# ScalarE's copy `lift_out` of the memory layer moved from the end of its step to right behind `copy_out`

## What was changed

On ScalarE, `lift_out(k)` goes from the last place of step k to the second, behind `copy_out(k-4)` and ahead of `features(k+1)` and `recall(k-2)`. The function itself and its waits are unchanged, and so is every other engine's program.

```diff
                 for k in range(-1, N + 5):
                     if 0 <= k - 4 < N:
                         copy_out(k - 4)
+                    if 0 <= k < N:
+                        lift_out(k)
                     if k + 1 < N:
                         features(k + 1)
                     if 0 <= k - 2 < N:
                         recall(k - 2)
-                    if 0 <= k < N:
-                        lift_out(k)
```

## What the kernel has to compute

```python
x = x + _L1_attn_b_ref(_layernorm(x), w_qkv, w_out, ln_g, ln_b, mem_beta)
# one segment, all heads; elu1(t) = elu(t) + 1
scores = einsum('bhnd,bhmd->bhnm', q_s, k_s) * SCALE      # q_s, k_s turned by rope
scores = where(mask, scores, -inf)
sdpa = einsum('bhnm,bhmd->bhnd', softmax(scores), v_s)
sq, sk = elu1(qn_s), elu1(kn_s)                           # q, k before rope
mem_out = (sq @ mem) / (sq @ z + 1e-06)
out = beta * mem_out + (1.0 - beta) * sdpa
prev_v = (sk @ mem) / (sk @ z)
mem = mem + sk.T @ (v_s - prev_v);  z = z + sk.sum(axis=2)
```

## Baseline

| | before |
|---|---|
| runs | 3029.38, 3029.48, 3034.1 us; median 3029.48 |
| the profiled execution, its own time | 3021.86 us |
| its span | 3020.1 us |
| busy over the whole span | TensorE 78%, VectorE 60%, ScalarE 47%, GpSimd 27% |
| mean granted TensorE clock | 0.861 |

### Profiler output for the unedited kernel

How to read it: one execution, slowest core, us unless ns; L and a number is a source line. 1 busy time by engine, 2 the same in 40 slices (tenths; PEclk the granted TensorE clock), 3 DMA queues, 4 the chain that set the end, 5 groups by cost and what they waited for, 6 DMA issues and landing times. The chain is left out here.

```text
span 3020.1 us, 81273 instructions
## 1 busy us (share of the span) xinstructions
PE 2353.6 (78%) x31568; PEld 1726.4 (57%) x31568; DVE 1799.7 (60%) x5666; ACT 1420.3 (47%) x3528; POOL 805.1 (27%) x808
## 2 busy tenths in 40 slices
PE   2458985669953799999999986957788888888777
PEld 1238983459951244444444445946666666667677
DVE  4463336653343765566665533357899899999632
ACT  1236653246642254455454453634455555555364
POOL 0006651016641000000000001633344444444245
PEclk9559996759985797899898895979999999999878
DMA  3001120011127020011111001121111111111112
GB/s 115 0 28 43 48 71 25 0 36 49 48 82 221 21 54 17 22 49 30 30 28 32 17 1 37 48 78 41 43 47 45 45 45 45 45 45 46 47 32 88
DMA packets 81517, 139.79 MB, mean 46 GB/s; under 512 B 18484, under 2 KB 37597, under 8 KB 78718
## 3 DMA queue, kind: packets, MB, share of 16 engines
q1 hardware_dynamic: 67326, 106.35, 11.2%
q0 software_dynamic: 13824, 28.34, 3.3%
HBM read 69.69 MB, written 35.18 MB: 35 GB/s over the span
## 5 line engine op out<-in xcount | busy, mean ns | idle before, releaser
L1211 ACT ACTIVATE ca_pt<-ca_ps 128x512 f32<-128x512 f32 (+3 forms) x768 | 352.5, 491 | 411.8 <-PE ca_ps L1298 274.3
L568 PE MATMUL ffn_ps<-ffn_xst,ffn_up_w 128*128 128x128 f32 x3456 | 430.2, 279 | 0.2 <-issue 0.2
L568 PEld LDWEIGHTS ffn_ps<-ffn_xst,ffn_up_w 128*128 128x128 f32 x3456 | 412.0, 196 | 1.2 <-issue 1.2
L682 DVE TENSOR_TENSOR ffn_hid<-ffn_sg,ffn_ps 128x512 f32<-128x512 f32 x216 | 148.6, 688 | 362.9 <-PE ffn_ps L568 360.0
L1410 DVE TENSOR_REDUCE ca_m_far<-ca_ps 128x1 f32<-128x128 f32 (+5 forms) x384 | 238.9, 622 | 160.8 <-PE ca_ps L1274 157.0
L409 POOL MEMSET ffn_later<- 128x128 f32 x4 | 0.8, 206 | 1224.1 <-POOLq L42 1224.1
L1607 POOL TENSOR_TENSOR im_pt_e<-im_pt,im_own 128x512 f32<-128x512 f32 x128 | 162.9, 1273 | 447.8 <-DVE im_pt L1860 447.8
L440 POOL DMA_INDIRECT ffn_xs<-ffn_x,ffn_token_at x216 | 208.9, 967 | 257.0 <-DVE ffn_token_at L665 192.4
L1274 PE MATMUL ca_ps<-ca_stacks 72*128 72x512 bf16 (+3 forms) x768 | 231.7, 369 | 58.0 <-DMA ca_stacks<-scratch_piece 36.4
L1294 PE MATMUL ca_ps<-ca_stacks 75*128 75x512 bf16 (+3 forms) x768 | 258.0, 355 | 6.5 <-ACT ca_pt L1211 3.4
L445 POOL DMA_INDIRECT ffn_y<-ffn_ys,ffn_result_at x216 | 210.3, 974 | 155.9 <-DVE ffn_ys L688 148.9
(11 more groups left out here) (312 smaller groups left out, 4844.7 us busy)
## 6 DMA issues: line engine op xcount, KB each, us to landing
im_mates<-im_t SPq DMA_DIRECT2D x256, 128.0 KB, 2.2
ca_stacks<-scratch_piece SPq DMA_DIRECT2D x96, 192.0 KB
ffn_got<-ffn_y SPq DMA_DIRECT2D x48, 256.0 KB, 5.8
ffn_x<-ffn_xn SPq DMA_DIRECT2D x32, 256.0 KB, 2.0
scratch_piece<-ca_piece SPq DMA_DIRECT2D x24, 256.0 KB, 2.9
w_w<-in_L_ffn_experts_w_dram SPq DMA_DIRECT2D x2, 2048.0 KB, 12.1
scratch_toeplitz<-scratch_bias SPq DMA_DIRECT2D x2, 2048.0 KB, 14.0
ffn_xs<-ffn_x,ffn_token_at POOLq DMA_INDIRECT x216, 2.6
```

The source lines that it names most:

```text
L568: last = nc.tensor.matmul(ps[:, bank, j * P:j * P + P], up_w[:, n % WS, first + j * P:first + j * P + P], xst[:, n % 2, :], start=True, st ...
L1211: nc.scalar.activation(pt[:, i % 8, lo - c0:hi - c0], ps[:, tile_bank(i), lo - c0:hi - c0], ACT.Exp, scale=SCALE).then_inc(p_ready, 1)
```

## Expected

The loop through ScalarE's copy was taken to bound the kernel at 6.24 us a step. Savings of 40 (steps 24 to 115), 12 (3 to 23) and 3 (116 to 127) make 55 us: 3029.5 to 2974 us, range 2942 to 3006.

## On the chip

New time over old: 0.9699, so faster.

The changed kernel takes 2939.12 us (median of 9 runs, 2926.74 to 2950.82), the kernel before 3034.06 (10 runs). The ratio is 0.9699, interval 0.9675 to 0.9723: by it the change is worth 91 us (84 to 98), where 55 were forecast. The profiled execution has a span of 2945.6 us. Whole runs of one kernel differ by over 20 us here, so what the pieces are worth is read from the memory layer itself, from its first L1831 (`sines`, once a step) to its last.

The account below looks back on a forecast made before the run.

Parts of the forecast that it names:

- The ring of 6.24 us through the copy: Closed loop: TensorE 3.41 us, ScalarE 2.19 ahead of the copy, 0.64 copy and signal; claimed to set each step's pace.
- (a): ScalarE: the copy ahead of the features costs nothing while 0.30 us of margin holds, at most 0.58 a step without it.
- the rival in which the copy holds the features: ScalarE sees `lift_keys` only near `project`'s end; features up to 0.5 us later, plain step 5.85, total 3000 us; chance 0.07.
- (b): `lift_values` gets the copy over 2 us early, opening the 6.24 us loop; a plain step then takes 5.40 us.
- The ring through p_ready: Second loop, through ScalarE's exponentials to VectorE's `sums` and L1865: 5.50 us a step where it alone decides.
- (c): Steps with an `add`, every fourth from step 24: L1878 falls behind `rotate`, so they keep 6.50 us.
- (d): Late mates make `rotate` end late and hold up `cosines`: 0.5 us in a quarter of the steps, 0.13 a step.
- The early steps: Steps 3 to 23, partly at TensorE's lower clock: two thirds of 0.9 us saved each, 21 x 0.6 = 12 us.
- anything below 2955 us: Better case: no late transfers, all steps at 5.35 us, 2918 us at the end of it; chance 0.10.
- The rule that spoke against it: Two-SBUF-input VectorE and SBUF-reading GpSimd instructions exclude each other; late `rotate` could also block `features` and `scale_p`; leans slow, unsized.

Follow-up runs that it names:

- the no-transfer kernel: The changed kernel without the mates' transfer, `rotate` reading t2 instead (another computation): layer 745.2 us against 711.8, ratio 0.9804 to the kernel before.
- the filled steps: Kernel before plus two extra 128x128 matmuls in each of steps 4 to 19: steps 3 to 23 took 134.0 us against 143.4, ratio 0.9964.

## Afterwards

### Why the prediction was right and where it was off

**What bounds it.** Right. The ring of 6.24 us through the copy was the pace: with half of L1878's time gone it did not move by a hundredth.

**(a) The copy ahead of the features is free.** Right: L1646 waits for `project` as before (127 waits), and the margin of 0.30 was measured as 0.29. That also refutes the rival in which the copy holds the features, and even a second copy cost the layer nothing.

**(b) A plain step.** Forecast 5.40; the mean of the 69 plain steps is 5.43 and their median 5.34. The ring through p_ready was named as the second one, and the copy between features and recall showed it at work, with 24.1 us of waits. In the change itself `sums` hardly waits for it (1.4 us), and VectorE is 97% busy. Its own work is most of the pace but not all: with u1 in PSUM, L1878 takes 0.16 us less in a plain step (0.42 against 0.59 in the mean, same chip), and the step is only 0.10 shorter (5.35 against 5.45). The rest is not taken apart here.

**(c) Add steps.** Forecast 6.50, measured 6.12 (8 of 23 blocked). The mechanism is right, its frequency was over-stated: I let every add step be blocked. 23 x (6.50 - 6.12) is 9 us. The trace of before could have told: the 6.50 was read from one blocked add step, but 13 of its 23 were free and their mean was 6.12.

**(d) Late transfers.** This term failed, in its size and in what it left out. I charged 0.5 us in a quarter of the steps, 12 us, for a `rotate` that ends late and holds up `cosines`. That happened in 6 of the 92 steps, by 0.2 to 0.6 us each, a little over 2 us in all. What it left out is the gain: a late transfer keeps `rotate` behind L1878 in the add steps, which is worth 0.9 us each time (6.65 against 5.74), and the no-transfer kernel, slower by 33 us, shows that the transfer as a whole helps. Terms (c) and (d) are one: 21 us together, less 2 for the plain steps, and the stretch from step 24 was off by 19.

**The early steps.** Forecast 12 us, measured 27.6. I saw the lower clock in the earlier trace rows and took it as a fixed cost that would eat a third of the gain. It went away with the change: 0.91 before, 1.00 after, from 2050 to 2160. That it fell because of TensorE's idle time is what the filled steps support; they brought back a part of it (0.97). The mis-sized term is this one, by 16 us. As an estimate, 12 of them are the lower clock: a step took 6.83 there in the old order and 6.24 later, at 1.00, which is 0.59 x 21.

**The sum.** 16 of the early steps and 19 of the late ones make the 35 us between the 55 forecast and the 89.5 measured. The prediction gave anything below 2955 us a chance of 0.10, and for another reason than the one that came: it thought of no late transfers at all, while the runs had them and were helped by them.

**The rule that spoke against it.** L1878 takes 1.34 us when `rotate` is already running, 0.57 at the tail of `spread`, and 0.42 in every step with one SBUF input. The Trainium skill (SBUF — State Buffer, Who interferes with whom) has a VectorE instruction with two SBUF inputs and a GpSimd one that reads SBUF exclude each other by order of issue, and these rows agree. I named it as leaning to the slow end; the new order brought L1878 ahead of `rotate` in most steps, and the sum came out too slow instead. That `features` or `scale_p` would be caught was not put to the test: neither overlapped a `rotate` in the trace of before or after. `sums` (L1846, two SBUF inputs) was caught by a late `rotate`, up to 0.58 us instead of 0.16 in steps 24 to 115.

### What to carry to other kernels

Look for the closed ring whose links follow each other at once, and check its length against the step: one short copy at the end of an engine's list can set the pace of 128 steps while no engine is over 92% busy. Put such a copy where its data has just come and the engine waits anyway, and look at what it is put ahead of: the place one instruction group later lost a third of the gain. Before a cost that one row shows is charged to every step of its kind, count in how many steps the trace has it: here 10 of 23. When idle time of TensorE goes away in a stretch whose clock is below 1.00, allow for some gain from the clock on top, and when another wait makes it idle, for some loss behind it.

### What the runs showed of the hardware that was not expected

- With extra matmuls of no use the mean granted clock of a stretch was 0.97, against 0.89 to 0.94 in three traces without them, and 21 steps took 134.0 us against 137.9 to 143.4. Each is one trace.
- Behind 17 of 22 idle spells of 1.73 us in the kernel without the transfer the clock fell (0.61 over 4 us in the one shown), and the next step took 6.8 to 6.9 us instead of 5.4. Behind 6 of the 8 such spells of the change it stayed at 1.00.
- An L1878 with both inputs in SBUF that meets a running GpSimd instruction ends 0.28 us after it, whether that is `rotate` (as at 2628.32 before) or `spread` (as at 2232.39 after).
- A VectorE instruction of 128x256 with one input in SBUF and one in PSUM takes 0.420 to 0.424 us in all 128 cases, many of them while GpSimd runs; with both in SBUF it takes 0.424 to 1.545.
- Writing 128x256 back to PSUM instead of SBUF costs VectorE 0.008 us (0.423 against 0.415).
